# Expert number of a dispatched block: read once into a register, four blocks ahead, in place of once before each layer

## The diff under test

The expert number of block q is now read once. The first four are read ahead of the loop, before the first `turn_rows`. Later ones are read in the second layer of block q-4, behind its chunk c == 1, that is after six of its nine matmuls have been issued. The register is kept and serves the first and the second layer of the block. The second layers of the shared expert pass no `amid` and read nothing. The waits and the matmuls are the same.

```diff
--- before.py
+++ after.py
@@ -1222,6 +1222,7 @@
     FW = FK * P
     RROWS = 3 * RING
     YRING = RING
+    AHEAD = 4
     NBACK = 4
     assert NBLK % RING == 0 and NT == B * NQ
 
@@ -1343,7 +1344,7 @@
                                                 zs[:, s * S:(s + 1) * S], start=True, stop=True)
                     last.then_inc(s_full, 1)
 
-            def layer2(n, hi, lo, e):
+            def layer2(n, hi, lo, e, amid=None):
 
                 since(pe, ey_ready, n - 1)
                 for c in range(FK):
@@ -1352,6 +1353,8 @@
                         last = nc.tensor.matmul(y_b(n), h(c, m),
                                                 w[0:m, bass.ds(e, 1), c, :].rearrange("p a n -> p (a n)"), start=c == 0 and i == 0,
                                                 stop=c == FK - 1 and i == 2)
+                    if c == 1 and amid is not None:
+                        expert_of(amid)
                 last.then_inc(ey_full, 1)
 
             def shared_second(s):
@@ -1364,8 +1367,10 @@
             pe.wait_ge(edge_ready, 3)
             shared_e = pe.value_load(shared_i[0:1, 0:1], min_val=0, max_val=NE)
 
+            expert = {}
+
             def expert_of(q):
-                return pe.value_load(blk_i[0:1, q:q + 1], min_val=0, max_val=NE)
+                expert[q] = pe.value_load(blk_i[0:1, q:q + 1], min_val=0, max_val=NE)
 
             def turn_rows(q):
                 pe.wait_ge(rows_in[(q // RING) % 3], 2 * 16 * (q // RROWS + 1))
@@ -1374,19 +1379,20 @@
                 nc.tensor.transpose(xt_b, rows[:, q % RROWS].rearrange("p a z -> p (a z)"), ident[:]
                                     ).then_inc(xt_full, 1)
 
-            def first_layer(q, e):
+            def first_layer(q):
                 pe.wait_ge(xt_ready, q + 1)
                 since(pe, prod_ready, q - 1)
                 for half in range(2):
                     last = nc.tensor.matmul(bank[2 * half + q % 2][:, 0:F], rows_t[:, q % 2, :],
-                                            wst[:, bass.ds(e, 1), half * F:(half + 1) * F
+                                            wst[:, bass.ds(expert[q], 1), half * F:(half + 1) * F
                                                 ].rearrange("p a n -> p (a n)"), start=True, stop=True)
                 last.then_inc(ug_full, 1)
 
-            def second_layer(q, e):
+            def second_layer(q):
                 pe.wait_ge(ht_lo, q + 1)
                 layer2(NT + q, lambda c, m: hid_hi[0:m, q % 2, c * P:(c + 1) * P],
-                       lambda c, m: hid_lo[0:m, q % 2, c * P:(c + 1) * P], e)
+                       lambda c, m: hid_lo[0:m, q % 2, c * P:(c + 1) * P], expert.pop(q),
+                       q + AHEAD if q + AHEAD < NBLK else None)
 
             shared_first(0)
             for s in range(B):
@@ -1396,11 +1402,13 @@
 
             pe.wait_ge(blk_ready, 1)
             pe.wait_ge(s_prod, FK * B)
+            for q in range(AHEAD):
+                expert_of(q)
             turn_rows(0)
             turn_rows(1)
-            first_layer(0, expert_of(0))
+            first_layer(0)
             turn_rows(2)
-            first_layer(1, expert_of(1))
+            first_layer(1)
             for q in range(NBLK):
                 pe.wait_ge(hid_ready, q + 1)
 
@@ -1410,12 +1418,12 @@
                                                hid[:, q % 2, c * P:(c + 1) * P], ident[:])
                 last.then_inc(ht_full, 1)
                 if q + 2 < NBLK:
-                    first_layer(q + 2, expert_of(q + 2))
+                    first_layer(q + 2)
                 if q + 3 < NBLK:
                     turn_rows(q + 3)
                 if q > 0:
-                    second_layer(q - 1, expert_of(q - 1))
-            second_layer(NBLK - 1, expert_of(NBLK - 1))
+                    second_layer(q - 1)
+            second_layer(NBLK - 1)
 
 
         @block.scalar
```

## The computation

```python
def _expert(x, w1, b1, w3, b3, w2, b2):
    h = jax.nn.silu((x @ w1 + b1) * (x @ w3 + b3))      # 256 -> 352, twice
    return h @ w2 + b2                                  # 352 -> 256
scores = jax.nn.softmax(xf @ gate_w.T, axis=-1)
_, idx = lax.top_k(scores + gate_b, 2)
w = jnp.take_along_axis(scores, idx, axis=-1)
rw = jnp.zeros((T, E)).at[jnp.arange(T)[:, None], idx].add(w)
h = jax.nn.silu((jnp.einsum('td,edh->teh', xf, w1) + b1) * (jnp.einsum('td,edh->teh', xf, w3) + b3))
oe = jnp.einsum('teh,ehd->ted', h, w2) + b2
y = jnp.einsum('te,ted->td', rw, oe)
z = _expert(xf, sw1, sb1, sw3, sb3, sw2, sb2)
return (y + z).reshape(shape)
```

## Baseline

| | us |
|---|---|
| median of 3 runs | 1093.21 |
| lowest and highest | 1089.65, 1095.94 |
| the profiled execution's own time | 1087.38 |
| its span | 1085.7 |
| PE busy in the span | 839.6 (77%) |
| DVE busy | 700.4 (65%) |
| ACT busy | 526.8 (49%) |

### Its profile

How to read it: one execution, slowest core, us unless ns; L and a number is a source line. 1 busy time by engine, 2 the same in 40 slices (tenths; PEclk the granted TensorE clock), 3 DMA queues, 4 the chain that set the end, 5 groups by cost and what they waited for, 6 DMA issues and landing times. The chain is left out here.

```text
span 1085.7 us, 19476 instructions
## 1 busy us (share of the span) xinstructions
PE 839.6 (77%) x5724; PEld 579.0 (53%) x5724; DVE 700.4 (65%) x1515; ACT 526.8 (49%) x1574; POOL 308.7 (28%) x361
## 2 busy tenths in 40 slices
PE   4568889889889898898897869796843888788730
PEld 2235656566556566575665545354742666666630
DVE  3158888878698788777987864656731545444445
ACT  1146556556556465565565535356621555555510
POOL 2302212202113122122030004647773333333320
PEclk9979999889899998899998989797985999999975
DMA  6330422503404304224037207030001222222249
GB/s 220 95 94 25 117 60 54 133 26 75 128 11 114 97 30 127 57 63 126 22 99 164 75 1 231 4 131 19 24 26 40 65 69 64 74 69 64 64 158 340
DMA packets 78117, 93.75 MB, mean 86 GB/s; under 512 B 34815, under 2 KB 66728, under 8 KB 74810
## 3 DMA queue, kind: packets, MB, share of 16 engines
q1 hardware_dynamic: 68282, 76.68, 26.0%
q0 software_dynamic: 5504, 11.54, 3.0%
q10 hardware_dynamic: 4224, 4.19, 1.1%
HBM read 61.73 MB, written 30.67 MB: 85 GB/s over the span
## 5 line engine op out<-in xcount | busy, mean ns | idle before, releaser
L579 ACT ACTIVATE probs<-s_b,nmax 128x512 f32<-128x512 f32 (+3 forms) x512 | 263.2, 526 | 238.6 <-PE t_b L476 139.1
L652 DVE TENSOR_REDUCE nmax<-s_b 128x1 f32<-128x512 f32 (+3 forms) x512 | 216.8, 483 | 80.3 <-PE s_b L464 78.5
L661 DVE COPY probs_t<-t_b 128x512 f32<-128x512 f32 (+1 forms) x384 | 206.6, 592 | 1.8 <-PE t_b L476 1.1
L461 PE MATMUL s_b<-ks,qs 96*128 96x512 bf16 (+3 forms) x512 | 135.8, 318 | 81.1 <-ACT probs L579 42.9
L476 PE MATMUL t_b<-ident,probs 128*128 128x128 f32 x1280 | 177.2, 290 | 1.5 <-DVE probs_t L661 1.5
L1352 PE MATMUL ebank<-ew_hi,split 128*128 (+1 forms) x624 | 135.5, 298 | 39.2 <-DVE split L1542 29.6
L476 PEld LDWEIGHTS t_b<-ident,probs 128*128 128x128 f32 x1280 | 151.3, 150 | 4.1 <-ACT probs L579 1.4
L461 PEld LDWEIGHTS s_b<-ks,qs 96*128 96x128 bf16 x512 | 51.3, 100 | 162.3 <-ACT probs L579 91.6
L1352 PEld LDWEIGHTS ebank<-ew_hi,split 128*128 128x128 f32 (+1 forms) x624 | 103.6, 192 | 61.6 <-issue 53.2
L1329 POOL DMA_INDIRECT yr_d<-arena x72 | 69.0, 959 | 151.7 <-DVE arena L1549 148.8
L579 ACT ACTIVATION_READ_ACCUMULATOR probs<-s_b,nmax 128x1 f32 x512 | 103.8, 203 | 0.0
(11 more groups left out here) (185 smaller groups left out, 1224.5 us busy)
## 6 DMA issues: line engine op xcount, KB each, us to landing
stack_d<-arena SPq DMA_DIRECT2D x16, 768.0 KB, 5.8
arena<-yr_d SPq DMA_DIRECT2D x16, 512.0 KB, 10.1
arena<-in_w_dram SPq DMA_DIRECT2D x9, 704.0 KB, 4.2
qs<-stack_d SPq DMA_DIRECT2D x16, 384.0 KB
ks<-stack_d SPq DMA_DIRECT2D x16, 384.0 KB
arena<-disp_d SPq DMA_DIRECT2D x36, 128.0 KB, 2.5
arena<-in_x_t_dram SPq DMA_DIRECT2D x8, 512.0 KB, 3.5
qs<-stack_d SPq DMA_DIRECT2D x16, 256.0 KB
```

The lines of the kernel that those rows point to most:

```text
L461: nc.tensor.matmul(s_b[u][:, at:at + (qt + 1) * P], qs[:, h, qt * P:(qt + 1) * P], ks[:, h, 0:(qt + 1) * P], start=True, stop=False)
L579: nc.scalar.activation(probs[:, h % 2, UNIT_AT[u] + at:UNIT_AT[u] + at + n], s_b[u][:, at:at + n], ACT.Exp, bias=nmax[:, h % 2, qt:qt + 1] ...
L652: v.tensor_reduce(nmax[:, slot, qt:qt + 1], s_b[u][:, at:at + (qt + 1) * P], AX_X, ALU.max, negate=True).then_inc(max_ready, 1)
L661: v.tensor_copy(probs_t[:, (h // GH) % 2, h % GH, u * S:u * S + n], t_b[u][:, 0:n]).then_inc(turned_out, 1)
```

## Timing with the edit

Run time went down by 4.9%.

| | us |
|---|---|
| median before, 4 runs | 1092.96 (1089.65 to 1095.94) |
| median after, 4 runs | 1039.38 (1037.83 to 1040.85) |
| ratio | 0.951, 95% interval 0.948 to 0.954 |
| span of the profiled execution | 1037.2 |
| its own time | 1038.97 |

What follows compares the result with a forecast made beforehand. TensorE's sequencer, held by two loads a block, bounds the loop: 1.85 us without loads plus a 0.4 us gap gives 2.25, 0.65 less over some 70 blocks, about 45 us; from 1093.2 to 1048 us, range 1032 to 1067.

Steps and rivals of the forecast that it cites:

- The main cause: Dispatched-block loop: TensorE's own sequencer, stopped by two expert-number loads per block, sets the 2.90 us period; change brings 2.25 us.
- the releaser named by the trace: Second layer: trace names VectorE's hidden_rest, prediction disbelieves it; if it holds, 29 us slower, 1122 us; chance of slower 0.05.
- a block without reads needs 1.85 us: Dispatched-block loop: without any load a block needs 2.90 - 0.32 - 0.73 = 1.85 us.
- the remaining read would cost 0.4 us: Middle of the second layer: the load that stays stops the sequencer some 0.85 us, leaving an estimated 0.4 us gap.
- the place hardly matters: Second layer's middle: sequencer's lead assumed about as before the first layer, so gap a little over the 0.32 us there.
- loops through ScalarE and VectorE might become the next limit: Dispatched-block loop: after the change these loops, not priced, may limit next; the range was widened upwards for that.

## Afterwards

### Why the prediction was right, and where its sizes were off

**The main cause.** The loop over the dispatched blocks was bound by TensorE's sequencer, which twice in each block stopped to read the expert number. The change takes one read away and puts the other where less depends on it, and the loop fell from 2.85 to 2.13 us a block, 51.6 of the 53.6 us saved (1092.96 to 1039.38 us). Without any read (every block takes the shared expert's register) a block took 1.87 us and the kernel 1017.77 us; with two reads in the middle of the second layer 2.74 us and 1082.98 us. The number and the shapes of the matmuls were the same in all of them.

**That the releaser named by the trace was wrong** (the prediction took VectorE's hidden_rest, the subtraction that makes the low part of a block's hidden values, for a bystander, as the second layer waits for the hidden_rest of the block before and not for the one named): right. With hidden_rest carried out twice in the kernel before, the time stayed at 1092.89 us, ratio 1.000 (0.997 to 1.003); had it been what held the second layer, about 1130 us would have come out.

**That a block without reads needs 1.85 us** (2.90 us less the two idle times of the weight loads): right, measured 1.87 us. Idle time between weight loads was a good measure of what reads cost.

**That the remaining read would cost 0.4 us** in the middle of the second layer: too high. It costs 0.27 us (12.3 us of idle time over 46 blocks), so the period came to 2.17 instead of 2.25 us, and the saving to 53.6 instead of 45 us. The term was sized by the idle time ahead of the first layer before the change, 0.32 us, and a little more for which no reason was given; the sequencer's lead over the array was taken to be about the same in both places. The lead is in fact shorter in the new place (by the medians, weight loads already queued go on starting until 0.32 us after the read's start, against 0.52 us at the old place), but so is the stop: from the read's start to the weight load behind it pass 0.74 us against 0.94 us. The read takes 0.30 instead of 0.39 us, as it no longer meets GpSimd's indirect store, and no semaphore wait stands behind it.

The Trainium skill, DMA: Bandwidth & Descriptors, section "Latency and other measured facts", puts a floor of about 600 ns on a `tensor_load`. Here the instruction TENSOR_LOAD itself takes 0.30 us, half of that, and the measured number decides; up to the end of the assertion behind it, register work included, it is 0.59 us.

**That the place hardly matters** was implied by taking the old idle time over to the new place. That was incomplete. One read a block, kept for both layers but left ahead of the first layer, gave 1068.23 us, 26.2 us less than the kernel before timed with it (1094.46 us), where the change gives 53.6 us. Ahead of the first layer the read lies in the loop through ScalarE (first layer, gate_copy, silu, read, next first layer; every read starts 0.053 to 0.055 us after a silu's end), and it also falls 1.3 to 1.6 us behind the start of an indirect store. With the store delayed the same kernel took 1058.09 us, 34.0 us less than its kernel before. So of the 27 us some 8 us (by the medians) to 12 us (by the loops) belong to the store, and the remaining 15 to 20 us to the place. In the middle of the second layer both are avoided, and 0.32 us of queued work covers part of the read.

**That loops through ScalarE and VectorE might become the next limit**: not for the changed kernel, as the kernel without reads was 21.6 us faster still. By its trace it was so for the variant that left the read ahead of the first layer, where, with the later store, the loop that holds the read takes 2.39 us and sets the block's time of 2.38 us.

That reading four blocks ahead matters, apart from allowing the place in the middle, was not tried.

### What to carry to other kernels

When a tensor engine with dynamic addresses shows idle weight loads put down to "issue", look for register reads on its sequencer before believing the engine named as releaser: check in the program which instance of that engine's work is really waited for. Read each index once and keep the register. Then place the read where queued work covers part of it and where no loop with another engine passes through it; here the place of the read that stays was worth as much (27 us, the store's share included) as dropping the other (26 us).

### What the runs showed of the hardware

A read of one number from SBUF into a register of TensorE's sequencer took 0.30 us, 0.59 us up to the end of its assertion and 0.74 us up to the weight load behind it in the program. In the middle of the second layer one such read a block cost 0.26 us, and a second right behind it 0.61 us more: the first was partly covered by queued work, the second hardly.

Such a read can be held up by GpSimd's indirect store. This one took 0.692 us, started at 930.9 us, and the store before it had started at 929.46 us (both of the kernel with the read kept ahead of the first layer):

```profile
929.46 0.96 POOL L1329 DMA_INDIRECT yr_d<-arena  x1 [1.58 <-DVE arena L1552]
```

```profile
L1368 PEldq TENSOR_LOAD <-blk_i x1: 692/692/692, 930.9 to 930.9; - x1
```

By the medians a store's packets run from 1.53 to 2.05 us after its start. In the kernel before, 27 of the 30 reads that started 1.25 to 1.64 us after a store's start ended 1.88 to 1.96 us after it, whenever they had started. The read shown is of the longest kind: SyncE's load of dispatched rows ran at the same time, and the packets of this store came only from 1.94 us on. Of the 34 reads of the same kernel as the one shown (870 to 970 us) that started 1.25 to 1.64 us after a store's start, the 8 that also met such a load took 0.512 to 0.748 us, the other 26 took 0.331 to 0.572 us. Such a load alone did not hold up a read: in the kernel after, 11 reads ran beside one and took at most 0.310 us. That reads are slowed by the store is shown by moving the store, with the read left where it was in the program: median 0.471 us with the store in its old place, 0.300 us with the later one. By which path the two meet, the descriptors or the data, stays open.
